# The value products of four attention heads as one TensorE step instead of two

## The edit

The two steps `mix_heads 0` (heads 0 and 1) and `mix_heads 1` (heads 2 and 3) become one, at the place in TensorE's order that `mix_heads 1` had. Its products, their tiles and their order within are the same; `av_mm` now counts one per sample. The entry of `mix_heads 0` (180509) leaves `STARTS`, and no other step of any engine changes its place.

```diff
-       (PE, "mix_heads", 0), (PE, "turn_inv", 0), (ACT_E, "turn_inv", 0), (PE, "mix_heads", 1), (DVE, "mix_heads", 0),
+       (PE, "turn_inv", 0), (ACT_E, "turn_inv", 0), (PE, "mix_heads", 0), (DVE, "mix_heads", 0),
...
             def mix_heads(_, s, n, before):
                 dve.wait_ge(inv_t_ready, n)
-                dve.wait_ge(av_mm, nth(n, 2, 2))
+                dve.wait_ge(av_mm, n)
...
-            def mix_heads(i, s, n, before):
-
-                if i == 0:
-                    pe.wait_ge(head_t_ready[0], nth(n, 2, 2))
-                    pe.wait_ge(head_t_ready[1], nth(n, 2, 1))
-                else:
-                    pe.wait_ge(head_t_ready[1], nth(n, 2, 2))
-                for u in range(T):
-                    for r in range(2):
-                        h = 2 * i + r
-                        mm = pe.matmul(banks[s][0][r * HD:(r + 1) * HD, i * NODES:(i + 1) * NODES],
-                                       vals[s][:, u, h * HD:(h + 1) * HD], probs_t[s][:, h, u, :],
-                                       start=(u == 0), stop=(u == T - 1))
+            def mix_heads(_, s, n, before):
+
+                pe.wait_ge(head_t_ready[0], nth(n, 2, 2))
+                pe.wait_ge(head_t_ready[1], nth(n, 2, 2))
+                for i in range(HEADS // 2):
+                    for u in range(T):
+                        for r in range(2):
+                            h = 2 * i + r
+                            mm = pe.matmul(banks[s][0][r * HD:(r + 1) * HD, i * NODES:(i + 1) * NODES],
+                                           vals[s][:, u, h * HD:(h + 1) * HD], probs_t[s][:, h, u, :],
+                                           start=(u == 0), stop=(u == T - 1))
                 mm.then_inc(av_mm, 1)
```

## What the kernel has to compute

```python
scores = jnp.einsum('bnhd,bmhd->bhnm', Q, K) * scale
scores = jnp.where(mask, -jnp.inf, scores)
attn = jax.nn.softmax(scores, axis=-1)
out = jnp.einsum('bhnm,bmhd->bnhd', attn, V).reshape(b, n, OUT_F)   # the value products
out = out @ Wo + bo
```

## Where the time went without the edit

| what | before |
|---|---|
| time, median of 3 | 2919.81 us |
| profiled execution: its time, its span | 2921.27 us, 2919.3 us |
| granted TensorE clock, mean | 0.991 |
| PE (TensorE matmul) busy | 2774.3 us (95%) |
| PEld (weight load) busy | 2484.4 us (85%) |
| DVE (VectorE) busy | 2316.9 us (79%) |
| ACT (ScalarE) busy | 2267.7 us (78%) |
| POOL (GpSimd) busy | 966.1 us (33%) |
| chain that ended last | PE 92%, DVE 6%, ACT 1%, issue 1% |
| PE idle before `scores` (L989), until DVE L742 | 73.3 us in 64 times |

### One profiled run, no edit

The page is one execution under the profiler, slowest core; times in us unless marked ns, Lnnn a source line. Parts: engine busy times, 40 slices in busy tenths (PEclk is TensorE's granted clock), DMA queues, the critical chain, the costliest instruction groups (busy, mean ns, idle before and its releaser), DMA issues.

```text
span 2919.3 us, 56959 instructions
## 1 busy us (share of the span) xinstructions
PE 2774.3 (95%) x20224; PEld 2484.4 (85%) x20224; DVE 2316.9 (79%) x8110; ACT 2267.7 (78%) x6023; POOL 966.1 (33%) x1231
## 2 busy tenths in 40 slices
PE   4899999999999999999999999999999999999996
PEld 4788888888888888888888888888888888888884
DVE  4778878878878878878778778788788788788774
ACT  3678778778787787787787787787787787787783
POOL 2233333333333333333333333333333333333322
PEclk9999999999999999999999999999999999999998
DMA  3000000000000000000000000000000000000000
GB/s 105 4 12 16 8 16 16 8 16 16 8 16 16 9 16 16 8 15 16 8 16 16 9 15 16 8 16 16 8 16 16 9 15 16 9 16 8 5 9 11
DMA packets 24587, 43.23 MB, mean 15 GB/s; under 512 B 3696, under 2 KB 6512, under 8 KB 24304
## 3 DMA queue, kind: packets, MB, share of 16 engines
q1 hardware_dynamic: 24304, 39.60, 4.4%
HBM read 22.81 MB, written 16.78 MB: 14 GB/s over the span
## 4 chain that ended last, share of the span: by engine, by line
PE 92%; DVE 6%; ACT 1%; issue 1%; POOL 0%; DMA 0%; POOLq 0%; SPq 0%; DVEq 0%
PE banks L790 15%; PE banks L797 14%; PE banks L803 14%; PE banks L798 13%; PE banks L842 12%; PE banks L815 11%; PE banks L1010 4%; PE banks L989 4%; DVE probs L742 3%; PE banks L854 2%; PE banks L1021 1%; PE banks L874 1%; DVE probs_t L564 1%; DVE norm L656 0%; ACT probs L525 0%
## 5 line engine op out<-in xcount | busy, mean ns | idle before, releaser
L375 POOL TENSOR_TENSOR var_eps<-mean_var,eps 128x2 f32<-128x2 f32 x256 | 55.6, 217 | 1025.3 <-DVE mean_var L645 1025.2
L790 PE MATMUL banks<-h_buf,probs_t 128*128 128x256 f32 x1536 | 377.7, 382 | 0.7 <-ACT probs_t L477 0.7
L815 PE MATMUL banks<-ident,probs 128*128 128x128 f32 x2048 | 307.2, 278 | 11.1 <-DVE probs L700 7.7
L790 PEld LDWEIGHTS banks<-h_buf,probs_t 128*128 128x128 f32 x1536 | 277.2, 193 | 30.0 <-ACT probs_t L477 1.4
L506 ACT ACTIVATE h_full_high<-banks 128x256 fp32r<-128x256 f32 x256 | 98.0, 383 | 253.6 <-PE banks L803 253.5
L797 PE MATMUL banks<-w_full_high,hid_high 128*128 128x258 f32 (+1 forms) x1024 | 282.2, 307 | 8.4 <-DVE w_full_low L584 7.8
L815 PEld LDWEIGHTS banks<-ident,probs 128*128 128x128 f32 x2048 | 234.3, 141 | 44.9 <-issue 15.6
L691 DVE SCALAR_TENSOR_TENSOR probs<-probs 128x256 f32<-128x256 f32 x512 | 262.4, 546 | 5.7 <-ACT probs L465 0.7
L387 POOL TENSOR_TENSOR x_cur<-x_cur,probs 128x256 f32<-128x256 f32 x128 | 91.3, 733 | 530.7 <-DVE probs L723 530.5
L471 ACT ACTIVATE probs<-probs,shift 128x256 f32<-128x256 f32 x512 | 256.6, 510 | 13.3 <-DVE probs L691 13.3
L798 PE MATMUL banks<-w_full_low,hid_high 128*128 128x258 f32 (+1 forms) x1024 | 258.2, 283 | 0.0
(11 more groups left out here) (151 smaller groups left out, 9269.6 us busy)
## 6 DMA issues: line engine op xcount, KB each, us to landing
x_in<-in_x_dram SPq DMA_DIRECT2D x64, 256.0 KB, 3.0
out_dram<-y_out SPq DMA_DIRECT2D x64, 256.0 KB, 3.2
probs_t<-in_L_gnn_mlp_w_dram SPq DMA_DIRECT2D x2, 512.0 KB, 7.5
probs<-in_L_gnn_W_fc_dram SPq DMA_DIRECT2D x1, 1024.0 KB, 8.8
w_gat<-in_L_gnn_W_dram SPq DMA_DIRECT2D x2, 256.0 KB, 5.3
probs_t<-in_L_gnn_a_dram SPq DMA_DIRECT2D x2, 256.0 KB, 6.9
hid_t<-in_L_gnn_a_fc_dram SPq DMA_DIRECT2D x1, 512.0 KB, 9.1
probs<-in_adj_dram SPq DMA_DIRECT2D x1, 256.0 KB, 3.3
```

Of the source, the lines that this page charges most:

```text
L790: mm = pe.matmul(out, a, b, start=(k == 0), stop=(k == len(lhs) - 1))
L815: tr = pe.transpose(bank[:, b * 2 * P + a * P:b * 2 * P + (a + 1) * P], src[:, a, b * P:(b + 1) * P], ident[:, :])
```

## Measured

Run time went up by 0.89%.

| | before | after |
|---|---|---|
| time, median (range) of 4 runs each | 2920.32 us (2919.52 to 2921.31) | 2946.47 us (2945.85 to 2946.99) |
| ratio after/before, 95% interval | | 1.0089 (1.0072 to 1.0107) |
| profiled execution: time, span | 2921.27 us, 2919.3 us | 2945.85 us, 2944.1 us |
| granted TensorE clock, whole span | 0.991 | 0.988 |
| chain that ended last | PE 92%, DVE 6%, ACT 1% | PE 73%, ACT 20%, DVE 5% |

What follows compares the result with a forecast made beforehand. TensorE was taken to bound the kernel (busy 95%, chain 92%). The uncovered gap outweighs the 0.2 to 0.3 us saved, losing about 0.25 us a sample, 16 us over 64 samples: 2936 us, range 2902 to 2954.

Steps and rivals of the forecast that it cites:

- the loss was sized at 0.25 us a sample: Rows 0 would start at 1529.8 in place of 1529.56, so each sample loses about 0.25 us, 16 us over 64 samples.
- the first pair's step covers a wait: Before project 1: without that step, project 1 starts at about 1524.45, does two records and stands until 1525.3 for `low_t`.
- what the change saves: One entry into and one exit from the 64-column products per sample: 0.2 to 0.3 us by TensorE's work alone.
- ScalarE and VectorE would not come earlier: ScalarE, busy without a break since waiting on TensorE at 1511.03, ends `low_t` at 1525.23 and won't be earlier.
- the rival by which the time would have ended at 2901 us: `low_t` and probabilities come half a microsecond earlier against TensorE, waits vanish, 64 times 0.3 us saved; faster had chance 0.22.
- the chain of waits, not one wait: Project 1 waits for `low_t`, passing on at 1526.7; turn_probs' second half then waits for the second probability tile until 1526.92.
- a second gate: The second half of turn_probs needs the second probability tile, which VectorE ends at 1526.92.
- the term behind the second gate: Rest of turn_probs, turn_inv and spread take about 1.0 us after the second probability tile; joint step starts at about 1527.95.
- the joint step was put at 1.8 us: The joint step of value products before rows 0 lasts 1.0 + 0.8 us, to 1529.8.

## Review

### Why the prediction was right, and where its sizes were off

The forecast was 2936 us, slower, in a range of 2902 to 2954; 2946.47 us was measured. The direction, the mechanism and the range held; the loss was sized at 0.25 us a sample and is 0.38.

**The main cause.** The value products of the first two heads had stood in TensorE's fixed list right where the list outruns ScalarE and VectorE. Taken from there, they leave a hole in which TensorE waits, and they are executed later all the same. This is what the prediction said: the first pair's step covers a wait. The stretch from the last heads' transposes (turn_heads 3) to the step behind the joint one (rows 0) grew from 5.59 to 5.97 us in every period, 64 x 0.38 = 24 us, while the rest of the period stayed at 38.38 us. Shown by filling the hole: 0.43 us a sample of added transposes at that place cost 28.1 us in the kernel before (2920.5 to 2948.6 us) and 0.9 us in the changed kernel (2946.5 to 2947.3 us). And shown by taking the waits away: with two of ScalarE's steps (up 1 and hid_high 1) moved behind `low_t`, the exponentials and the copies that TensorE waits for, and TensorE's list untouched, the changed kernel took 2909.4 us in place of 2946.5.

**Right: what the change saves.** The prediction put one entry into and exit from the 64-column products at 0.2 to 0.3 us. By the trace, turn_heads passes on 0.09 us sooner and the joint step takes 1.87 us in place of 2 x 1.01 us: 0.24 us. With the waits nearly taken away by the new order of ScalarE's steps the whole stretch was 0.28 us a sample shorter than in the kernel before, and the kernel took 2909.4 us, 11 us less than that one; the kernel before was not run with this order. The Trainium skill (TensorEngine Tiling (Array Packing), Key Properties) says that a change of tiling mode drains TensorE. The traces agree, with a price: in the kernel before, weight load is idle for 0.17 us ahead of a 128x64 step and for 0.39 us behind it; in the changed kernel it is idle for 0.38 us behind the joint step, once a sample in place of twice.

**Right: ScalarE and VectorE would not come earlier.** This was the rival by which the time would have ended at 2901 us. `low_t` ends 1.26 us after turn_heads began in both kernels and the probabilities 2.95 and 2.94 us: ScalarE works with no gap over 0.12 us from its last long wait for TensorE, 13 us ahead, so TensorE's arriving at project 1 earlier moves nothing.

**Right: the chain of waits, not one wait.** The prediction let project 1, held up by `low_t`, pass on at 2.73 us after turn_heads began (1526.7 on its clock); it does. It then named the probabilities as a second gate and counted on from there. That gate is the one that sets the time: the first probability tile ends at 2.68 us, so it would have kept turn_probs until 2.73 us without any wait for `low_t`, and that the two coincide is chance. Moving the `low_t` activation alone to an earlier place in ScalarE's queue took away the first wait entirely, and TensorE stood 0.53 us at the second gate: opening one gate of a row gains nothing while the next stands. The changed kernel even became 10 us slower with it (2956.9 us), because the move made the probabilities 0.14 us later (64 x 0.14 = 9 us).

**Off: the term behind the second gate.** From the second probability tile to the joint step the prediction allowed 1.0 us, counted from TensorE's work alone, so that the joint step would start 3.98 us after turn_heads began; it started at 4.10. Two things were left out: a weight load that a wait has exposed, and a third gate, ScalarE's copy of project 1's second half, for which spread now waits (it ends at 3.79 us and spread's second weight load starts at 3.84; spread takes 0.39 us in place of 0.32). Then the joint step was put at 1.8 us and took 1.87. These 0.12 and 0.07 us, less 0.05 by which the prediction had rounded its sum up (3.98 + 1.8 is 5.78, and it wrote 1529.8, which is 5.83), are the 0.14 us from its start of rows 0 (5.83) to the measured 5.97: 64 x 0.14 = 9 us of the 10 that the forecast was short of.

### What to carry to other kernels

In a list that an engine executes in fixed order, a step has two values: its own time, and the wait that it covers. Before moving or joining steps, put the end times of the other engines' deliveries beside the start that each following step would get, one gate after the other; a merge that saves a transition is worth it only when the place it empties was not a cover. To test whether there is slack, put harmless work of known size in that place: it is free exactly where the engine waits.

### What the runs showed of the hardware

VectorE and GpSimd take turns in some operations where both read SBUF. Two VectorE operations on probabilities (SCALAR_TENSOR_TENSOR, 128x256, both operands in SBUF) took 0.82 us with GpSimd idle, and 1.18 us when a pair of GpSimd multiplications started at the same moment. Read one by one, the operations take turns: VectorE's first takes 0.42 us as it does alone; GpSimd's first ends 0.47 us after that; VectorE's second, which takes 0.42 us alone, takes 0.78 us and ends 0.28 us after GpSimd's first; GpSimd's second ends 0.47 us after that. The timeline of the kernel before shows it more plainly: the same pair behind a GpSimd addition that had started 0.06 us ahead, and later with GpSimd idle:

```profile
1497.57 1.28 POOL L409 TENSOR_TENSOR y_out<-y_out,x_cur 128x512 f32<-128x512 f32 x1
...
1497.63 1.84 DVE L691 SCALAR_TENSOR_TENSOR probs<-probs 128x256 f32<-128x256 f32 x2
...
1521.88 0.82 DVE L691 SCALAR_TENSOR_TENSOR probs<-probs 128x256 f32<-128x256 f32 x2
```

Of the 1.84 us the first operation has 1.50 us, and it ends 0.29 us after GpSimd's. A pair of scalings (L700) took 0.83 in place of 0.60 us beside GpSimd's subtraction. The Trainium skill (SBUF — State Buffer, SBUF: two separate sides) has GpSimd and VectorE (in operations with two SBUF inputs, or in a two-port mode) share one port pair, as an exclusive lock for the whole instruction that blocks the other fully. The traces agree: in each of these meetings the operation that started second ended only after the other had.

Idle weight load of a fixed size may carry the name of a releaser that had long been done: 0.39 us behind the 64-column step are put down to ScalarE's `low_t` in the trace of the kernel before and to issue in that of the same kernel with 0.43 us of TensorE work added ahead of it, with the same 15.8 us in 41 times.
